# Mixture-of-experts stage: first product with the hidden features on the partitions

### Which function is being tuned?

```python
probs = _softmax(t @ gate_W + gate_b)
idx, gw = argmax(probs), max(probs)
hid = gelu(einsum('nd,edf->enf', t, W1) + b1[:, None, :])     # f: FF = 512
out_all = einsum('enf,efd->end', hid, W2) + b2[:, None, :]
out = einsum('ne,end->nd', one_hot(idx, 8), out_all) * gw[:, None]
```

### What was edited?

The first product is turned around: instead of one matmul with the tokens as stationary operand and 512 columns of W1 as moving operand, four matmuls take 128 columns of W1 each as the stationary operand, and the tokens move. The hidden tile comes out with the features on the partitions, the layout that the second product needs, so its four transposes and the copy of them out of PSUM go. b1 then belongs to a partition and is added by the activation that does the gelu, in four instructions of 128 columns; the addition on VectorE goes. b1 is loaded as 32 rows of 128 and transposed once, where it was broadcast to 128 partitions. VectorE copies the tile's 128 x 512 part of W1 into one of two fixed buffers, for the four matmuls to read, and takes over ScalarE's copy of the transposed tokens. The pipeline is one step shorter: the scatter's delay is 6, where it was 7.

```diff
--- before.py
+++ after.py
@@ -1740,26 +1740,26 @@
         ps = lambda n, s, d=F32: ctx.enter_context(nc.psum_tensor(n, s, d))
         sems = lambda names: [ctx.enter_context(nc.semaphore("c_" + n)) for n in names.split()]
 
-        w1, b1 = sb("w1", [D, E * FF]), sb("b1", [P, E * FF])
+        w1, b1 = sb("w1", [D, E * FF]), sb("b1", [E * FC, P])
+        b1_col = sb("b1_col", [P, E * FC])
+        w1_of = [sb(f"w1_of{i}", [D, FF]) for i in range(2)]
         w2, b2 = sb("w2", [P, E * FC * D]), sb("b2", [P, E * D])
         place = [sb(f"place_c{i}", [P, 1], I32) for i in range(RINGT)]
         target = [sb(f"target{i}", [P, 1], I32) for i in range(RINGT)]
         rows = [sb(f"rows_c{i}", [P, ROW]) for i in range(RINGT)]
         tT = [sb(f"tT_c{i}", [D, P]) for i in range(2)]
-        pre = [sb(f"pre{i}", [P, FF]) for i in range(2)]
-        hid = [sb(f"hid{i}", [P, FF]) for i in range(2)]
         hidT = [sb(f"hidT{i}", [P, FF]) for i in range(2)]
         ffn = [sb(f"ffn{i}", [P, D]) for i in range(2)]
         res = [sb(f"res_c{i}", [P, D]) for i in range(2)]
         t_ps = [ps(f"t_ps{i}", [P, 512]) for i in range(2)]
         h_ps = [ps(f"h_ps{i}", [P, FF]) for i in range(2)]
-        hT_ps = [ps(f"hT_ps{i}", [P, FF]) for i in range(2)]
         o_ps = [ps(f"o_ps{i}", [P, 512]) for i in range(2)]
 
 
         weights_in = dma["weights_in"][0]
-        cleared, t_turned, tT_made, h_mm, pre_made, hid_made, h_turned, hidT_made, o_mm, ffn_made, res_made, target_made, place_seen, res_seen = sems(
-            "cleared t_turned tT_made h_mm pre_made hid_made h_turned hidT_made o_mm ffn_made res_made target_made place_seen res_seen")
+        (cleared, b1_turned, b1_made, w1_made, t_turned, tT_made, h_mm, hidT_made, o_mm, ffn_made, res_made, target_made, place_seen,
+         res_seen) = sems("cleared b1_turned b1_made w1_made t_turned tT_made h_mm hidT_made o_mm ffn_made res_made target_made "
+                          "place_seen res_seen")
 
         place_in, row_in, out_put = dma["place_in"], dma["row_in"], dma["out_put"]
 
@@ -1814,10 +1814,15 @@
             at_least(pe, tT_made, j - 1)
             pe.transpose(t_ps[r % 2][:, 0:P], rows[r][:, 0:D], ident[:, :]).then_inc(t_turned, 1)
 
-        def copy_t(act, j, r):
-            act.wait_ge(t_turned, j + 1)
-            at_least(act, h_mm, j - 1)
-            nc.scalar.activation(tT[r % 2][:, :], t_ps[r % 2][:, 0:P], ACT.Copy).then_inc(tT_made, 1)
+        def copy_t(dve, j, r):
+            dve.wait_ge(t_turned, j + 1)
+            at_least(dve, h_mm, j - 1)
+            nc.vector.tensor_copy(tT[r % 2][:, :], t_ps[r % 2][:, 0:P]).then_inc(tT_made, 1)
+
+        def choose_w1(dve, j, r):
+            e = dve.value_load(tile_expert[0:1, bass.ds(j, 1)], min_val=0, max_val=E - 1)
+            at_least(dve, h_mm, j - 1)
+            nc.vector.tensor_copy(w1_of[r % 2][:, :], w1[:, bass.ds(e * FF, FF)]).then_inc(w1_made, 1)
 
         expert = {}
 
@@ -1825,33 +1830,22 @@
             expert[r] = pe.value_load(tile_expert[0:1, bass.ds(j, 1)], min_val=0, max_val=E - 1)
 
         def hidden(pe, j, r):
-            e = expert[r]
             pe.wait_ge(tT_made, j + 1)
-            at_least(pe, pre_made, j - 1)
-            pe.matmul(h_ps[r % 2][:, :], tT[r % 2][:, :], w1[:, bass.ds(e * FF, FF)], start=True, stop=True).then_inc(h_mm, 1)
-
-        def add_b1(dve, j, r):
-            e = dve.value_load(tile_expert[0:1, bass.ds(j, 1)], min_val=0, max_val=E - 1)
-            dve.wait_ge(h_mm, j + 1)
-            at_least(dve, hid_made, j - 1)
-            nc.vector.tensor_tensor(pre[r % 2][:, :], h_ps[r % 2][:, :], b1[:, bass.ds(e * FF, FF)], ALU.add).then_inc(pre_made, 1)
-
-        def gelu(act, j, r):
-            act.wait_ge(pre_made, j + 1)
-            at_least(act, h_turned, j - 1)
-            nc.scalar.activation(hid[r % 2][:, :], pre[r % 2][:, :], ACT.Gelu_apprx_tanh).then_inc(hid_made, 1)
-
-        def turn_hidden(pe, j, r):
-            pe.wait_ge(hid_made, j + 1)
+            pe.wait_ge(w1_made, j + 1)
             at_least(pe, hidT_made, j - 1)
             for c in range(FC):
-                ins = pe.transpose(hT_ps[r % 2][:, c * P:(c + 1) * P], hid[r % 2][:, c * P:(c + 1) * P], ident[:, :])
-            ins.then_inc(h_turned, 1)
-
-        def copy_hidden(act, j, r):
-            act.wait_ge(h_turned, j + 1)
+                ins = pe.matmul(h_ps[r % 2][:, c * P:(c + 1) * P], w1_of[r % 2][:, c * P:(c + 1) * P], tT[r % 2][:, :],
+                                start=True, stop=True)
+            ins.then_inc(h_mm, 1)
+
+        def gelu(act, j, r):
+            e = act.value_load(tile_expert[0:1, bass.ds(j, 1)], min_val=0, max_val=E - 1)
+            act.wait_ge(h_mm, j + 1)
             at_least(act, o_mm, j - 1)
-            nc.scalar.activation(hidT[r % 2][:, :], hT_ps[r % 2][:, :], ACT.Copy).then_inc(hidT_made, 1)
+            for c in range(FC):
+                ins = nc.scalar.activation(hidT[r % 2][:, c * P:(c + 1) * P], h_ps[r % 2][:, c * P:(c + 1) * P],
+                                           ACT.Gelu_apprx_tanh, bias=b1_col[:, bass.ds(e * FC + c, 1)])
+            ins.then_inc(hidT_made, 1)
 
         def output(pe, j, r):
             e = expert[r]
@@ -1883,23 +1877,28 @@
         @block.scalar
         def _(act):
             bc = lambda v, n: v.rearrange("e f -> (e f)").rearrange("(o n) -> o n", o=1).broadcast_to([P, n])
-            act.dma_start(b1[:, :], bc(prm["b1"], E * FF)).then_inc(weights_in, 16)
+            act.dma_start(b1[:, :], prm["b1"].rearrange("e (c p) -> (e c) p", p=P)).then_inc(weights_in, 16)
             act.dma_start(b2[:, :], bc(prm["b2"], E * D)).then_inc(weights_in, 16)
             act.dma_start(w2[:, :].rearrange("p (e c d) -> p e c d", e=E, c=FC),
                           prm["W2"].rearrange("e (c p) d -> p e c d", p=P)).then_inc(weights_in, 16)
-            steps(act, [(copy_t, 3), (gelu, 4), (copy_hidden, 5)])
+            act.wait_ge(b1_turned, 1)
+            nc.scalar.activation(b1_col[:, :], o_ps[0][:, 0:E * FC], ACT.Copy).then_inc(b1_made, 1)
+            act.wait_ge(b1_made, 1)
+            steps(act, [(gelu, 4)])
 
         @block.gpsimd
         def _(pool):
             pool.wait_ge(cleared, 1)
-            steps(pool, [(gather, 1), (put, 7)])
+            steps(pool, [(gather, 1), (put, 6)])
             for i in range(2):
                 pool.wait_ge(out_put[i], 8 * tiles)
 
         @block.tensor
         def _(pe):
             pe.wait_ge(weights_in, 64)
-            steps(pe, [(load_expert, 4), (hidden, 4), (load_expert, 6), (turn_hidden, 5), (turn_t, 3), (output, 6)])
+            pe.transpose(o_ps[0][:, 0:E * FC], b1[:, :], ident[0:E * FC, 0:E * FC]).then_inc(b1_turned, 1)
+            pe.wait_ge(b1_made, 1)
+            steps(pe, [(hidden, 4), (turn_t, 3), (load_expert, 5), (output, 5)])
 
         @block.vector
         def _(dve):
@@ -1908,7 +1907,7 @@
                 ins = nc.vector.memset(r[:, :], 0.0)
             ins.then_inc(cleared, 1)
             dve.wait_ge(weights_in, 64)
-            steps(dve, [(keep_target, 2), (add_b1, 4), (add_b2, 6)])
+            steps(dve, [(keep_target, 2), (choose_w1, 3), (copy_t, 3), (add_b2, 5)])
```

### What does the profiler show before the change?

How to read it: one execution, slowest core, us unless ns; L and a number is a source line. 1 busy time by engine, 2 the same in 40 slices (tenths; PEclk the granted TensorE clock), 3 DMA queues, 4 the chain that set the end, 5 groups by cost and what they waited for, 6 DMA issues and landing times. The chain is left out here.

```text
span 4995.7 us, 91593 instructions
## 1 busy us (share of the span) xinstructions
PE 4093.3 (82%) x28496; PEld 1995.2 (40%) x28497; DVE 3735.8 (75%) x4637; ACT 2625.3 (53%) x4958; POOL 3010.8 (60%) x2185
## 2 busy tenths in 40 slices
PE   8977888888888888888888858888888887874998
PEld 5632222222222222222222225565555665553666
DVE  4536788888888788878887848888888987873554
ACT  3335666666666666666666624444444443432554
POOL 0016677666676676766766635665565665654776
PEclk9978999999999999999999969999899999986999
DMA  6610000000000000000000010100001101003222
GB/s 270 239 30 17 15 14 14 14 14 14 14 21 14 14 14 14 14 14 14 20 15 14 9 30 18 23 16 23 23 16 23 23 16 23 13 11 88 73 72 58
DMA packets 209893, 172.96 MB, mean 35 GB/s; under 512 B 122715, under 2 KB 194527, under 8 KB 205344
## 3 DMA queue, kind: packets, MB, share of 16 engines
q1 hardware_dynamic: 185152, 127.24, 8.8%
q0 software_dynamic: 18864, 38.07, 2.5%
q10 hardware_dynamic: 5680, 4.74, 0.3%
HBM read 113.03 MB, written 58.32 MB: 34 GB/s over the span
## 5 line engine op out<-in xcount | busy, mean ns | idle before, releaser
L504 POOL TENSOR_TENSOR hc<-h_ring,c_st 128x870 f32<-128x870 f32 x688 | 1284.4, 1878 | 452.2 <-DVE h_ring L496 439.2
L496 DVE TENSOR_TENSOR_SCAN h_ring<-a,dx_ps 128x870 f32<-128x870 f32 x688 | 1353.1, 1967 | 130.6 <-DVE dx_ps L489 109.1
L489 DVE TENSOR_TENSOR dx_ps<-dx_ps,b_st 128x870 f32<-128x870 f32 x688 | 724.5, 1053 | 383.1 <-PE dx_ps L441 369.7
L481 ACT ACTIVATE a<-dt_ps,a_neg 128x432 f32<-128x432 f32 x1376 | 776.4, 616 | 349.9 <-PE dt_ps L441 344.6
L441 PE MATMUL dt_ps<-dt,spread 32*128 32x435 f32 x2752 | 825.0, 612 | 0.0
L441 PE MATMUL dx_ps<-dtx,spread 32*128 32x435 f32 x2752 | 734.0, 610 | 61.9 <-DVE h_ring L496 59.8
L471 PE MATMUL y_ps<-hc,gather 128*32 128x435 f32 x2752 | 705.5, 594 | 12.4 <-POOL hc L504 12.2
L1311 POOL TENSOR_TENSOR p_main<-e,srec 128x1280 f32<-128x1280 f32 x128 | 298.5, 2332 | 528.2 <-DVE srec L1305 528.2
L1263 PE MATMUL s_ps<-k_heads,qT 128*128 128x435 f32 (+1 forms) x768 | 360.5, 616 | 104.0 <-POOL k_heads L1251 45.5
L441 PEld LDWEIGHTS dx_ps<-dtx,spread 32*128 32x128 f32 x2752 | 220.8, 195 | 562.2 <-DVE h_ring L496 353.9
L1390 ACT ACTIVATE oT<-m_ps 128x256 f32<-128x256 f32 x128 | 49.2, 384 | 604.1 <-PE m_ps L1379 604.1
(11 more groups left out here) (270 smaller groups left out, 7787.0 us busy)
## 6 DMA issues: line engine op xcount, KB each, us to landing
slab<-in_x_dram SPq DMA_DIRECT2D x11, 4992.0 KB, 17.3
h_kept<-h SPq DMA_DIRECT2D x43, 217.5 KB, 2.4
h_again<-h_kept SPq DMA_DIRECT2D x43, 217.5 KB, 2.8
h<-outb SPq DMA_DIRECT2D x43, 217.5 KB, 3.0
patches_in<-proj SPq DMA_DIRECT2D x43, 214.5 KB, 3.8
proj<-res POOLq DMA_DIRECT2D x11, 832.0 KB, 11.5
rows<-t_tok SPq DMA_DIRECT2D x32, 258.0 KB
hT<-h SPq DMA_DIRECT2D x32, 256.0 KB, 3.0
```

What stands on the lines that cost most here:

```text
L481: nc.scalar.activation(a[r][:, k, :, 1:L], dt_ps[:, k, 0:T].rearrange("d (g l) -> d g l", g=G)[:, :, 1:L], ACT.Exp, scale=a_neg[:, l, 4 * ...
L489: nc.vector.tensor_tensor(u.rearrange("p (k t) -> p k t", k=2), dx_ps[j % 2][:, :].rearrange("p (k t) -> p k t", k=2)[:, :, 0:T], b_st[l][ ...
L496: nc.vector.tensor_tensor_scan(h[r][:, :, :].rearrange("p k t -> p (k t)"), a[r][:, :, :, :].rearrange("p k g l -> p (k g l)"), u, 0.0, AL ...
L504: nc.gpsimd.tensor_tensor(hc[r][:, :, :], h[r][:, :, :], c_st[l][:, :].rearrange("p (o t) -> p o t", o=1).broadcast_to([P, 2, T]), ALU.mul ...
```

### What were the times without the change?

| | before |
|---|---|
| time, median of 3 | 4995.83 us (4991.37 to 4998.26) |
| the profiled execution's own time | 4997.36 us |
| its span | 4995.7 us |
| mean granted TensorE clock | 0.91 |
| TensorE busy in the span | 4093.3 us (82%) |
| VectorE, ScalarE, GpSimd busy | 3735.8, 2625.3, 3010.8 us |

### Did it help?

The edit hardly moved the run time (-0.27%).

| | before | after |
|---|---|---|
| time, median of 9 | 4995.83 us (4989.74 to 4998.60) | 4980.45 us (4970.31 to 4991.51) |
| ratio, 95% interval | | 0.9973 [0.9962, 0.9983] |
| the profiled execution's own time | 4997.36 us | 4991.51 us |
| its span | 4995.7 us | 4989.8 us |

A forecast was written before the change was run, and what follows sets the result against it. The prediction took TensorE and GpSimd to bound the tile loop, with GpSimd's floor staying at about 2.65 us a tile. Savings of 3 + 7 + 2.6, about 12 us, gave 4984 us, range 4970 to 5014.

The forecast's parts named there:

- forecast sum of 3 + 7 + 2.6 us: Whole expert stage: GpSimd's loop waits 3, b1's load net of its transpose 7, shorter pipeline end 2.6; about 12 us.
- Two engines stand at their limit, and GpSimd's stays.: Tile loop: TensorE busy 94%, GpSimd never resting; GpSimd's two DMAs keep their floor of about 2.65 us a tile.
- 3 us over the loop, from GpSimd's waits for VectorE's results.: Tile loop: GpSimd's 5.8 us of waits for VectorE's results go, mostly the usual gap; about 3 us over the stage.
- 8 us for the 2.1 MB of b1, less 1 us for its transpose.: Stage start: no waiting for broadcast b1, 8 us at 260 GB/s, less about 1 us for transposing b1.
- One step less in the pipeline saves one tile, 2.6 us.: Stage end: one pipeline step less saves about one tile, 2.6 us.
- TensorE goes to 1.9 us a tile, VectorE stays well under 2.6 us.: Tile loop: TensorE falls from about 2.5 to 1.9 us a tile; VectorE, copies replacing its addition, stays well under 2.6.
- The strongest rival, the copy of W1 holding up GpSimd by 0.23 us a tile, 35 us in all.: Tile loop: VectorE's W1 copy delays GpSimd's DMAs, 35 us over 152 tiles, about 5019 us; chance of slower 0.22.

### Why was the prediction right, and which of its terms were not?

The kernel was forecast to go from 4996 to 4984 us and went to 4980.45 us, a ratio of 0.9973 [0.9962, 0.9983]; in a second measurement it took 4984.52 us, 0.9977 [0.9966, 0.9988]. From the issue of the last stage's weight loads to the end the traces give 12.5 us less (451.99 to 439.46 us), for a forecast sum of 3 + 7 + 2.6 us. The main cause is the earlier start, not the cheaper arithmetic: the first result came 8.0 us earlier, and the loop over the tiles gave 4.6 us. The larger part of the earlier start is the 2.1 MB broadcast load of b1: put back, unused but waited for, it made the first result 5.2 and 6.1 us later and the stage 6.2 and 7.5 us longer in two pairs of traces, about half of the gain. In the loop the end of TensorE's limit gave way at once to GpSimd's. That the sum came out so near is in part luck: one of its terms measured next to nothing, and the other two were too small.

- *Two engines stand at their limit, and GpSimd's stays.* Right, and it is why removing TensorE work moved so little. Between the 9th and the 141st result the loop went from 2.70 to 2.67 us a tile. With the scatter moved from GpSimd to a plain store by SyncE, the kernel before stayed at 2.70 us: TensorE held it. The changed kernel with the same edit went to 2.52 us, and its loop from 399.6 to 375.5 us: there GpSimd had held it. Only without GpSimd's limit does the change show what it is worth to the loop, 403.3 against 375.5 us.
- *3 us over the loop, from GpSimd's waits for VectorE's results.* That the loop would give little was right, and it gave 4.6 us; the price was luck. It was read from 5.8 us of waits for results, less the usual gap of 0.3 us in most of them. They are 19 waits, none longer than 0.3 us: nothing but the gap, which stands before every gather and scatter of the changed kernel too, there as "issue". What the loop gained is the distance between TensorE's pace, 2.70 us, and GpSimd's, 2.67 us. GpSimd's mean gather also became slower, 1047 ns where it was 1036, though the forecast said that nothing touches its DMAs.
- *8 us for the 2.1 MB of b1, less 1 us for its transpose.* The first result came 8.0 us earlier for these 7, but the load was priced too high. With it put back all weights landed 4.7 and 5.1 us later. The rate of 260 GB/s was the mean of a 20 us window whose first 3.7 us lay ahead of the loads; over the rest of it the rate was 319 GB/s, or 6.6 us for 2.1 MB. Between the landing of the weights and the first tile on TensorE lay 0.7 us, in which b1 was transposed and copied. The other 2.5 to 2.9 us of the earlier first result were not forecast: beside the kernel with the load put back, the kernel before began its first gather 3.4 to 3.8 us later, so that its first tile reached TensorE 0.9 to 1.3 us later, and this tile took 1.6 us longer from there to its result. Why its places and gathers came so late stays open; the load stood first in its queue there and second when it was put back.
- *One step less in the pipeline saves one tile, 2.6 us.* This step failed. With the scatter's delay of 7 steps put back alone the stage became 0.43 us longer, and two traces of the same kernel differ by 0.51 us. The number of gathers and scatters is the same, GpSimd stands idle for about 5 us ahead of its first scatter, and the seventh gather simply goes there. Counting a step as a tile holds when every step costs the limiting engine a turn, and here it costs it nothing. What the step less in TensorE's and VectorE's part of the pipeline is worth was not tried; the end behind the last result is as long as before, 12.6 against 12.5 us.
- *TensorE goes to 1.9 us a tile, VectorE stays well under 2.6 us.* Both sizes were off, without a part in the sum. TensorE is busy for 86% of a 2.67 us tile, 2.3 us, since the 0.60 us for the four transposes counted ends that overlap the next matmul (they took 0.44 us on the chain of work that ended last), and eight matmuls take 1.16 us here. VectorE is busy for 54% of the loop, and still the chain of the changed kernel without the scatter on GpSimd, at 2.52 us a tile, runs through VectorE's instructions and its sequencer's work between them. Its busy time alone did not show that; no run took that work away.
- *The strongest rival, the copy of W1 holding up GpSimd by 0.23 us a tile, 35 us in all.* It exists at about a tenth of that size: with the copy taken out of the loop the stage was 3.6 to 4.1 us shorter (435.33 us), the mean gather 1019 ns instead of 1047. The 5019 us worked out for it lay above the forecast's own range.

What the runs leave open besides is the size in whole-kernel time beyond the stage: the part ahead of it differed by up to 12.7 us between executions, and whether the changed program shifts it by a microsecond or two on average was not tried.

### What carries over to other kernels?

When two engines share the pace of a loop, price a change to one of them only down to the other's floor, and look for the rest of its effect at the ends: here the bytes that the stage no longer waits for (6.2 to 7.5 us) were worth more than all that TensorE was spared in 152 tiles (4.6 us). Take a rate of transfer from a window that lies wholly inside the transfer, and take from a wait the gap that stands there anyway. A shorter software pipeline saves nothing by itself if the limiting engine keeps its number of operations and has idle time while the pipeline fills (here 0.4 us of 440). Measure a stage from its own first event when the code ahead of it wanders by more than the effect.

### What did the runs show of the hardware?

A VectorE copy from SBUF to SBUF and a GpSimd indirect DMA slow each other when they meet, and with few exceptions it is the later one that pays. Four lines of the changed kernel's timeline, two meetings:

```profile
...
4621.37 1.02 POOL L1809 DMA_INDIRECT out_dram<-res_c,target  x1 [0.30 <-issue]
...
4622.07 0.56 DVE L1825 COPY w_of<-w 128x512 f32 x1 [0.55 <-issue]
...
4625.27 0.43 DVE L1825 COPY w_of<-w 128x512 f32 x1 [0.78 <-issue]
4625.34 1.25 POOL L1795 DMA_INDIRECT rows_c<-rows,place_c  x1 [0.30 <-issue]
...
```

The copy of 128 x 512 takes 0.43 us where it meets no such DMA (427 ns in the mean with the scatter off GpSimd). At 4622.07 it starts inside a scatter and takes 0.56 us, the scatter its usual 1.02. At 4625.27 the copy starts 0.07 us ahead of a gather: the copy takes 0.43, the gather 1.25 us. Worked out from the timeline between 4600 and 4900 us: of 112 gathers the 19 that met a copy took 1.18 us in the mean, the other 93 took 1.02; the 95 scatters that met one took 1.01 us, as without. Without the copies the mean gather took 1019 ns. The Trainium skill, in "SBUF — State Buffer", section "Who interferes with whom", says that a VectorE instruction in a mode with two ports contends with GpSimd for a shared pair of ports, and that whoever issues first has the pair for the whole instruction while the other fully blocks. The order agrees with this trace. The loss is smaller than the recorded overlap, but it grows with it one for one: copies that lay under the end of a scatter for 0.14, 0.32 and 0.37 us lost nothing, 0.13 and 0.19 us, and gathers that began with 0.36 and 0.20 us of a copy left lost 0.23 and 0.07 us. That is a full block less about 0.13 us at the start of a gather and 0.18 us at the end of a scatter; whether GpSimd leaves the ports free in these edges of its recorded time no run shows.

Also unexpected: from the last result to the end of the kernel 12.5 us pass with the indirect scatter and 6.2 us with a plain store of the same tile by SyncE; and VectorE's sequencer took 23.1% and 15.5% of a chain of 10 us by two lines that load a register, in a loop whose VectorE is busy for little more than half of the time.
